# Two adaLN blocks on eight cores: pairwise routing, one scan for two states, the split on GpSimd, another load order

## The chip, the cores and the metric

The kernel runs on all 8 cores of one Trainium2 chip. Each core computes one of the eight sequences (1,024 tokens of 128 features), with its own copy of the weights; no core waits for another. The metric is the device time of the slowest core in microseconds (us). Engines are named as in the profile: PE is TensorE, DVE is VectorE, ACT is ScalarE, POOL is GpSimd, SP is the engine that issues the DMAs here.

## The reference, cut to what matters

Two blocks follow each other, each with a mixer and an expert layer, each under a layer norm with a scale and a shift from a conditioning vector, and each added back to `x` with a gate.

The mixer of both blocks is a selective state space model with 16 states per channel (256 channels in block 0, 128 in block 1):

```python
def step(h, inp):
    x_t, dt_t, B_t, C_t = inp
    dA = jnp.exp(dt_t[..., None] * A)
    h = dA * h + dt_t[..., None] * B_t[:, None, :] * x_t[..., None]
    y = jnp.einsum('bds,bs->bd', h, C_t)
```

Both expert layers have 8 experts, of which each token uses the two with the highest router logit, a tie going to the lower number. In block 0 the weights are the two softmax probabilities over all eight, and a ninth, shared expert is added with a sigmoid gate:

```python
topw, topi = jax.lax.top_k(probs, K)
combine = jnp.zeros((n, E)).at[jnp.arange(n)[:, None], topi].add(topw)
```

## The kernel before, in words

**Tiling.** The recurrence is laid out with channel and state on the partitions: a tile has 32 channels times 4 states on 128 partitions, for two such groups of states beside each other (`i` = 0, 1), over a chunk of up to 256 time steps. Block 0 has 4 chunks of 256 steps with 16 tiles each (64 tiles). Block 1 has 5 chunks of 128, 256, 256, 256 and 128 steps with 8 tiles each (40 tiles, of which 16 have half the width).

**A tile of block 0.** SP spreads `dt` and `dt*x` over the state partitions by DMA (`dt_rep`, `dtx_rep`). ACT makes `da = exp(dt*A)` in two instructions (L968). DVE makes `u = dtx_rep * b_rep` (`product`, L1161) into PSUM; `b_rep` lies in PSUM as well, as PE writes it. DVE then runs the recurrence as two `tensor_tensor_scan` instructions of 256 elements (`scan0`, L1176), one per `i`, each starting from a `[P,1]` column `carry0` of the chunk before. Their inputs are `da0` in SBUF and `u` in PSUM, their output `h` is in SBUF. POOL multiplies `h` with `c_rep` in one instruction of 512 elements (`hc`, L839), and PE sums over the states (`sums0`, L1510). ACT copies the last columns of `h` into `carry0` for the next chunk (L1066).

**A tile of block 1.** Here POOL makes the product, into `u1` in SBUF (`u1`, L860), ACT writes `da` into the PSUM buffers that block 0 no longer uses (`u` and `b_rep`, L986), and DVE runs two scans (`scan1`, L1192) with one input in PSUM and one in SBUF. The sum over states is PE's directly (L1523).

**Routing.** For each chunk DVE runs a chain of small instructions (`route`, from L1321 to L1346): 18 for block 0, 17 for block 1, on 16 elements per partition (8 where the chunk has one tile of tokens). It finds the maximum, its place, masks it, finds the second, and makes the weights. Each instruction waits for the one before. ACT makes `exp` of the logits (`ex`, L995). In block 0, four more DVE instructions per chunk (`split`, L1225 to L1228) cut the weights into three bfloat16 parts for PE.

**The rest of DVE's work**: layer norm statistics (L1129, L1136), `hw0` and `hws` (products of the expert activations with the weights, L1237, L1252), residual additions (L1208), and in block 1 `mix1`, 64 instructions of 128x128 that add up the eight experts (L1293).

**Order.** Every engine runs a list in a fixed order that is written out in `PLANNED` (a position for each step, by engine). An engine waits for semaphores at the head of its list, and what is behind waits too. `BANKS` tells which of the 4 PSUM banks of `mm` each PE result takes, `KEEP_WARM` how many dummy matmuls with the identity PE runs ahead of each (L1369). SP's loads stand in the order `rows`, `first`, `mix0`, `x`, `conv0`, `moe0`, `blk1`, `low`, `x_rest`, `mods`.

Of the kernel before, what the change touches and what calls it, by code (L numbers as in the profile page):

```python
# [18 lines left out]
ALU = mybir.AluOpType  # L19
# [3 lines left out]
P = 128  # L23
# [16 lines left out]
GATE_MIN = 0.25  # L40
EPS = 1e-5
CW = 256
BANK = 512
WARM = 12
MB = 4
# [13 lines left out]
UB = 2  # L59
DP0, DP1 = 6, 4  # L60
HP = 4
SP0, SP1 = 8, 6
UP = 3
PARTS = 3
NSPLIT = 4
NR0, NR1 = 18, 17
BELOW = -1e30
# [26 lines left out]
def tasks():  # L94
# [12 lines left out]
    for name in ("x", "first", "conv0", "rows", "mix0", "x_rest", "mods", "low", "moe0", "blk1"):  # L107
# [3 lines left out]
    put("pe", "warm_up", "mods_a", "mods_b", "gate_rows", "low_rank")  # L111
    put("dve", "mods_a", "mods_b", "neg_a", "gates")
    for pos in range(4):
        for c in range(N1 if pos == 3 else N0):
            for engine, names in (("dve", "stats aggr"), ("pool", "var_eps rstd shift"), ("act", "norm hT"), ("pe", "xnT")):
                for name in names.split():
                    order[engine].append((name, (pos, c)))
# [10 lines left out]
    each("dve", "scan0", NP0, 2)  # L128
# [6 lines left out]
    each("dve", "split", N0, NSPLIT)  # L135
# [9 lines left out]
    each("dve", "scan1", NP1, 2)  # L145
# [7 lines left out]
    for f in range(2):  # L153
        for c in range(N1 if f else N0):
# [10 lines left out]
        "load": (3, 1, 4, 0, 2, 8, 9, 7, 5, 6),  # L165
# [38 lines left out]
        "low_rank": (7,),  # L204
        "norm": (2, 11, 12, 14, 87, 149, 205, 258, 125, 177, 232, 291, 264, 313, 365, 367, 371),
# [33 lines left out]
    },  # L239
    "dve": {  # L240
        "mods_a": (2,),
        "mods_b": (10,),
        "neg_a": (3,),
        "gates": (12,),
        "stats": (0, 4, 6, 7, 71, 155, 242, 331, 137, 214, 300, 398, 338, 423, 486, 497, 520),
        "aggr": (1, 5, 8, 9, 72, 156, 243, 332, 138, 215, 302, 399, 339, 424, 487, 498, 521),
        "dt0": (11, 46, 73, 148),
        "ygate0": (67, 151, 236, 324),
        "residual0": (70, 154, 241, 330),
        "shared": (128, 210, 296, 394),  # L250
        "hws": (132, 211, 297, 395),
        "residual_moe0": (136, 213, 299, 397),
        "product": (13, 14, 17, 20, 23, 26, 29, 32, 35, 38, 41, 44, 48, 51, 54, 57, 60, 63, 66, 74, 77,
# [11 lines left out]
        "split": (99, 100, 101, 102, 184, 185, 186, 187, 268, 269, 270, 271, 366, 367, 368, 369),  # L265
# [83 lines left out]
def adaln_blocks(nc, x_in, w, out):  # L349
    order = plan()  # L350
    with ExitStack() as ctx:
# [1383 lines left out]
```

## Time and profile before

The median of three runs is 330.15 us (328.96 to 331.74). The profiled execution took 329.82 us, with a span of 328.0 us on core 0, the slowest; the eight spans lie between 321.8 and 328.0 us.

| engine | busy us | share | instructions |
|---|---|---|---|
| PE matmul | 273.7 | 83% | 1518 |
| DVE | 262.2 | 80% | 648 |
| ACT | 217.3 | 66% | 449 |
| POOL | 170.5 | 52% | 228 |

Busy time is the union of the instructions of an engine. PE's holds the dummy matmuls (L1369, 52.3 us), and its matmuls are pipelined, so that 83% is not PE at its peak. DVE's busy share is low in the first tenth of the span, where weights and inputs are loaded, and nine tenths from there on. The granted TensorE clock of core 0 is 0.794 of full speed in the mean.

### The profile page before, as it was taken

What the parts mean: (1) busy time and instruction counts of PE and PEld (TensorE: products, weight loads), DVE (VectorE), ACT (ScalarE), POOL (GpSimd) and SP (SyncE); (2) the same over time, 40 slices, a digit from 0 to 9 for tenths busy, and PEclk for the clock granted to TensorE, in tenths of its full rate; (3) what the DMA queues carried; (4) which work ended last, traced back from release to release, by engine and by line L of the source; (5) the groups of instructions that cost most, each with busy time, mean ns of one, the idle gap of its engine ahead of it and who ended that gap; (6) DMA issues with size and microseconds to landing.
All of it is one profiled execution on the core that took longest, in us unless ns stands there. A gap on an engine that the chain in (4) does not pass through costs nothing. (4 is left out here: it accounts for less than half of the span.)

```text
span 328.0 us, 5225 instructions; the slowest of 8 cores (321.8 to 328.0 us)
## 1 busy us (share of the span) xinstructions
PE 273.7 (83%) x1518; PEld 191.9 (59%) x1518; DVE 262.2 (80%) x648; ACT 217.3 (66%) x449; POOL 170.5 (52%) x228
## 2 busy tenths in 40 slices
PE   7799997989988699999698977558798878478792
PEld 7568764548746467786567664336576663256430
DVE  1022499995989985899998899996999989998876
ACT  3415999685778766998875799198898865362200
POOL 7552865863444473555566246696156656583000
PEclk9697885786886656888868887599999979756968
DMA  7932812372730017330002400004300262000000
GB/s 140 300 124 87 203 30 71 85 175 66 173 85 0 6 34 207 86 93 2 1 0 56 141 0 2 0 0 120 77 2 1 50 181 72 16 1 3 0 16 24
DMA packets 20238, 22.40 MB, mean 68 GB/s; under 512 B 2505, under 2 KB 18289, under 8 KB 20082
## 3 DMA queue, kind: packets, MB, share of 16 engines
q1 hardware_dynamic: 20210, 22.07, 26.1%
q8 instruction: 12, 0.20, 0.2%
q14 instruction: 16, 0.13, 0.1%
HBM read 8.76 MB, written 0.72 MB: 29 GB/s over the span
## 5 line engine op out<-in xcount | busy, mean ns | idle before, releaser
L839 POOL TENSOR_TENSOR sums<-h,c_rep 128x512 f32<-128x512 f32 x64 | 81.2, 1272 | 63.3 <-DVE h L1176 58.4
L1176 DVE TENSOR_TENSOR_SCAN h<-da,carry,u 128x256 f32<-128x256 f32 x96 | 66.6, 733 | 0.3
L968 ACT ACTIVATE da<-dt_rep,pack_mix 128x256 f32<-128x256 f32 x128 | 56.0, 500 | 1.9 <-DVE h L1176 1.4
L1369 PE MATMUL mm<-ident 128*128 128x128 f32 x320 | 52.3, 320 | 2.6 <-DVE x L1293 2.4
L1369 PEld LDWEIGHTS mm<-ident 128*128 128x128 f32 x320 | 47.8, 229 | 7.4 <-issue 3.5
L1161 DVE TENSOR_TENSOR u<-dtx_rep,b_rep 128x512 f32<-128x512 f32 x64 | 44.1, 692 | 5.7 <-DMA dtx_rep<-dtx 2.4
L878 ACT ACT_TABLE_LOAD x26 | 33.4, 1283 | 0.5
L860 POOL TENSOR_TENSOR u<-dtx_rep,dt_rep 128x512 f32<-128x512 f32 x16 | 20.5, 1286 | 21.4 <-DVE sums L1192 21.4
L1510 PE MATMUL mm<-sums,state_sum 128*32 128x256 f32 x256 | 24.5, 513 | 7.2 <-POOL sums L839 7.2
L1588 PE MATMUL mm<-pack_moe,hw 128*128 128x128 f32 x144 | 24.5, 328 | 4.9 <-DVE hw L1252 3.1
L900 ACT ACTIVATE xn<-x,shift,rstd 128x128 f32<-128x128 f32 x32 | 14.0, 486 | 20.8 <-POOL shift L814 20.8
L1588 PEld LDWEIGHTS mm<-pack_moe,hw 128*128 128x128 f32 x144 | 22.2, 234 | 9.6 <-DVE hw L1237 4.3
L1564 PE MATMUL mm<-hB,pack_moe 128*128 128x256 f32 x80 | 24.7, 440 | 3.6 <-ACT h_act L1016 1.9
L860 POOL TENSOR_TENSOR u<-rep 128x256 f32<-128x256 f32 (+1 forms) x24 | 21.4, 918 | 5.5 <-DVE sums L1192 4.7
L1129 DVE BATCH_NORM_STATS2 stats<-x 128x6 f32<-128x128 f32 x32 | 7.7, 284 | 18.4 <-DMA x<-in_x 18.0
L1293 DVE SCALAR_TENSOR_TENSOR x<-mm,comb,x 128x128 f32<-128x128 f32 x64 | 19.9, 344 | 3.1 <-PE mm L1660 1.9
L1176 DVE TENSOR_TENSOR_SCAN h<-da,u 128x256 f32<-128x256 f32 x32 | 20.2, 672 | 2.1 <-ACT da L968 1.9
L1564 PEld LDWEIGHTS mm<-hB,pack_moe 128*128 128x128 f32 x80 | 15.4, 213 | 8.2 <-ACT h_act L1016 3.0
L1660 PE MATMUL mm<-pack_blk,hB 128*128 128x512 f32 x32 | 18.9, 711 | 1.3 <-DVE x L1293 0.7
L1192 DVE TENSOR_TENSOR_SCAN sums<-b_rep,carry,u 128x256 f32<-128x256 f32 (+1 forms) x32 | 20.0, 666 | 0.0
L1192 DVE TENSOR_TENSOR_SCAN sums<-u,carry 128x256 f32<-128x256 f32 (+1 forms) x32 | 19.7, 663 | 0.0
L1443 PE MATMUL mm<-hA,w_conv 128*128 128x256 f32 x64 | 19.1, 451 | 0.0
(180 smaller groups left out, 499.4 us busy)
## 6 DMA issues: line engine op xcount, KB each, us to landing
dt_rep<-dt SPq DMA_DIRECT2D x32, 128.0 KB, 2.6
dtx_rep<-dtx SPq DMA_DIRECT2D x32, 128.0 KB, 2.6
c_rep<-rows SPq DMA_DIRECT2D x4, 512.0 KB, 4.1
dt_rep<-ddx SPq DMA_DIRECT2D x16, 128.0 KB, 3.1
pack_moe<-in_moe SPq DMA_DIRECT2D x1, 1216.0 KB, 11.3
rep<-ddx SPq DMA_DIRECT2D x16, 64.0 KB, 2.1
dtx_rep<-rows SPq DMA_DIRECT2D x2, 512.0 KB, 4.4
rep<-ddx SPq DMA_DIRECT2D x8, 128.0 KB, 2.8
```

Of the source, the lines that this page charges most:

```text
L839: pool.tensor_tensor(sums0[:, p % SP0, :, 0:n], h[:, p % HP, :, 0:n], v, ALU.mult).then_inc(s_hc, 1)
L860: pool.tensor_tensor(u1[:, q % UP, :, 0:n], b_rows, dtx_k.unsqueeze(1).to_broadcast([P, 2, n]), ALU.mult).then_inc(s_u1, 1)
L878: act.preload_act_table_set("natural_log_exp_and_others")
L968: ins = act.activation(da0[:, p % DP0, i, 0:n], dt_rep[:, c % 2, n * k:n * k + n], ACT.Exp, scale=a0[:, k, s:s + 1])
L1161: dve.tensor_tensor(u[:, p % UB, :, 0:n], dtx_rep[:, c % 2, n * k:n * k + n].unsqueeze(1).to_broadcast([P, 2, n]), b_rep[:, ip, :, 0:n], A ...
L1176: ins = dve.tensor_tensor_scan(h[:, p % HP, i, 0:n], da0[:, p % DP0, i, 0:n], u[:, p % UB, i, 0:n], carry0[:, ring, i:i + 1] if c else 0.0 ...
L1192: ins = dve.tensor_tensor_scan(sums1[:, q % SP1, i, 0:n], da1(q)[:, i, 0:n], u1[:, q % UP, i, 0:n], carry1[:, ring, i:i + 1] if c else 0.0 ...
L1293: ins = dve.scalar_tensor_tensor(out=x[:, i, :], in0=bank_of("expert1", c, hh, i - v.start)[:, D * e:D * e + D], scalar=comb1[:, i, ee:ee ...
L1369: pe.matmul(mm[:, b, 0:P], ident[:], ident[:], start=True, stop=True)
L1510: ins = pe.matmul(v[R * k:R * k + R, CW * m:CW * m + n], state_sum[:], sums0[:, (KPH * b + k) % SP0, i, 0:n], start=False, stop=(ip == IP ...
L1564: ins = pe.matmul(v[:, CW * k:CW * k + n], w1[:, 2 * j + k, :], hB[:, A0[c]:A0[c] + n], start=True, stop=True)
L1588: ins = pe.matmul(acc[:, D * i:D * i + D], src[:, P * i:P * i + P], w2[:, e, :], start=(e == 0 and i == 0), stop=(e == NE), skip_group_che ...
```

## The change

- **Scan.** `da`, `h`, `sums` and `u` become rings in SBUF whose slots have 514 columns: a reset column in front of each of the two states' 256. The column of `da` is zero, so the state starts anew from the column of `u`, which holds zero or the carry. One scan of 514 elements (257 for the narrow chunks) replaces two of 256. `u` and `da` of both blocks now lie in SBUF; PSUM gets 6 banks for `mm` in place of 4. The rings have 8 slots for `da`, 6 for `h`, 8 for `sums`, 4 for `u`, shared by both blocks.
- **Carry.** POOL copies two tiles' carries into the reset columns (`uc0`, 24 times, `uc1`, 20 times), after ACT has made `carry0` or `carry1`.
- **Routing.** 12 instructions for block 0 and 10 for block 1: for every pair of experts whether the other's logit is at least as high and whether it is higher (64 comparisons a token, 128 elements per partition and instruction), a mask for ties, a maximum, a sum that gives each expert's place, and the weights of those on places 0 and 1. ACT takes the exponential with the negated maximum as bias and sums it up, one instruction a tile of tokens.
- **Split** runs on POOL, the first layer norm's `var_eps` and `neg_mean` on DVE.
- **Loads** in the order `first`, `x`, `conv0`, `mix0`, `rows`, `x_rest`, `mods`, `low`, `blk1`, `moe0`; `x_rest` waits for `conv0` to land.
- **PE** runs 14 more dummy matmuls behind `mods_a`; those of `KEEP_WARM` go from 160 to 191. All lists of `PLANNED` are new. On DVE's, most products and scans of block 0 still alternate; in places four products stand ahead of four scans.

```diff
-MB = 4
+MB = 6
+SEG = CW + 1
-UB = 2
-DP0, DP1 = 6, 4
-HP = 4
-SP0, SP1 = 8, 6
-UP = 3
+DP = 8
+HP = 6
+SP = 8
+UP = 4
-NR0, NR1 = 18, 17
+NR0, NR1 = 12, 10
...
+        da = sb("da", [P, DP, 2 * SEG])
+        h = sb("h", [P, HP, 2 * SEG])
+        sums = sb("sums", [P, SP, 2 * SEG])
+        u = sb("u", [P, UP, 2 * SEG])
-        u = ps("u", [P, UB, 2, CW])
...
+        def run_of(tile, slots, at, n):
+            return tile[:, at % slots, 0:2 * SEG] if n == CW else tile[:, at % slots, SEG - n:SEG + n + 1]
...
+            def uc0(j):
+                p = PC0 + 2 * j
+                scanned(pool, p + 2 - UP)
+                pool.wait_ge(s_carry0, j + 1)
+                pool.tensor_copy(heads(u, UP, p), carry0[:, p % PC0:p % PC0 + 2, :]).then_inc(s_uc0, 1)
...
-                ins = dve.tensor_tensor_scan(h[:, p % HP, i, 0:n], da0[:, p % DP0, i, 0:n], u[:, p % UB, i, 0:n],
-                                             carry0[:, ring, i:i + 1] if c else 0.0, ALU.mult, ALU.add)
+                if c:
+                    dve.wait_ge(s_uc0, ((c - 1) * PC0 + ring) // 2 + 1)
+                dve.tensor_tensor_scan(run_of(h, HP, p, n), run_of(da, DP, p, n), run_of(u, UP, p, n), 0.0, ALU.mult, ALU.add
+                                       ).then_inc(s_scan0, 1)
...
-                ins = dve.tensor_tensor_scan(sums1[:, q % SP1, i, 0:n], da1(q)[:, i, 0:n], u1[:, q % UP, i, 0:n],
-                                             carry1[:, ring, i:i + 1] if c else 0.0, ALU.mult, ALU.add)
+                dve.tensor_tensor_scan(run_of(sums, SP, NP0 + q, n), run_of(da, DP, NP0 + q, n), run_of(u, UP, NP0 + q, n),
+                                       carry1[:, q % PH, 0:1] if n < CW and q >= PH else 0.0, ALU.mult, ALU.add).then_inc(s_scan1, 1)
...
+                elif j == 2:
+                    ins = dve.tensor_tensor(behind, other, own, ALU.is_ge)
+                elif j == 3:
+                    ins = dve.tensor_tensor(above, other, own, ALU.is_gt)
+                elif j == 4:
+                    ins = dve.tensor_tensor(behind, behind, tie[:].unsqueeze(1).to_broadcast([P, n, NE, NE]), ALU.mult)
+                elif j == 5:
+                    ins = dve.tensor_tensor(behind, behind, above, ALU.max)
+                elif j == 6:
+                    ins = dve.tensor_reduce(place[:, f, v, :], behind, AX.X, ALU.add)
+                elif j == 7:
+                    ins = dve.reciprocal(total[:, f, v], total[:, f, v])
+                elif j == 8:
+                    ins = dve.scalar_tensor_tensor(out=pick[:, f, v, :], in0=place[:, f, v, :], scalar=TOP - 0.5,
+                                                   in1=ex[:, f, v, :], op0=ALU.is_lt, op1=ALU.mult)
```

## Rows read from the trace of the kernel before

**Rows 1.** Windows: start, end us; length, each engine's busy us and instruction count; clock, DMA.

```profile
0.00:36.20 36.20, 31.95 (x136) 26.14 (x137) 6.41 (x27) 15.23 (x26) 19.44 (x63) 0.81 0.62 166
...
264.90:309.40 44.50, 32.91 (x199) 21.84 (x198) 40.99 (x142) 19.37 (x59) 20.94 (x30) 0.77 0.13 33
```

**Rows 2.** Groups by line, the scans: out<-in, shapes, count | busy us, mean ns | idle before.

```profile
L1176 DVE TENSOR_TENSOR_SCAN h<-da,carry,u 128x256 f32<-128x256 f32 x96 | 66.6, 733 | 0.3
L1176 DVE TENSOR_TENSOR_SCAN h<-da,u 128x256 f32<-128x256 f32 x32 | 20.2, 672 | 2.1 <-ACT da L968 1.9 <-ACT carry L1066 0.2
L1192 DVE TENSOR_TENSOR_SCAN sums<-b_rep,carry,u 128x256 f32<-128x256 f32 (+1 forms) x32 | 20.0, 666 | 0.0
L1192 DVE TENSOR_TENSOR_SCAN sums<-u,carry 128x256 f32<-128x256 f32 (+1 forms) x32 | 19.7, 663 | 0.0
L1192 DVE TENSOR_TENSOR_SCAN sums<-u 128x128 f32<-128x128 f32 x8 | 2.9, 406 | 0.2 <-POOL u L860 0.2
L1192 DVE TENSOR_TENSOR_SCAN sums<-b_rep,u 128x128 f32<-128x128 f32 x8 | 2.8, 404 | 0.0
```

**Rows 3.** Timeline, a tile of block 0: start us, us, instruction, idle before.

```profile
95.32 0.70 DVE L1161 TENSOR_TENSOR u<-dtx_rep,b_rep 128x512 f32<-128x512 f32 x1
95.93 1.38 DVE L1176 TENSOR_TENSOR_SCAN h<-da,carry,u 128x256 f32<-128x256 f32 x2
...
97.39 1.27 POOL L839 TENSOR_TENSOR sums<-h,c_rep 128x512 f32<-128x512 f32 x1 [0.82 <-DVE h L1176]
```

**Rows 4.** Groups by line and form, GpSimd's.

```profile
L839 POOL TENSOR_TENSOR sums<-h,c_rep 128x512 f32<-128x512 f32 x64 | 81.2, 1272 | 63.3 <-DVE h L1176 58.4 <-PE mm L1510 2.8 <-issue 1.9
L860 POOL TENSOR_TENSOR u<-dtx_rep,dt_rep 128x512 f32<-128x512 f32 x16 | 20.5, 1286 | 21.4 <-DVE sums L1192 21.4
L860 POOL TENSOR_TENSOR u<-rep 128x256 f32<-128x256 f32 x16 | 11.4, 739 | 1.9 <-DVE sums L1192 1.1 <-DMA rep<-rows 0.6
...
L800 POOL TENSOR_SCALAR var_eps<-mean_var 128x2 f32<-128x2 f32 x15 | 3.4, 224 | 15.2 <-DVE mean_var L1136 14.7
```

**Rows 5.** Timeline, small VectorE instructions while GpSimd runs, in two places.

```profile
85.38 1.27 POOL L839 TENSOR_TENSOR sums<-h,c_rep 128x512 f32<-128x512 f32 x1 [0.51 <-DVE h L1176]
...
85.61 0.17 DVE L1326 TENSOR_TENSOR lgs<-mm,mx 128x16 f32<-128x16 f32 x1
85.81 0.87 DVE L1330 SCALAR_TENSOR_TENSOR pick<-lgs,rev 128x16 f32<-128x16 f32 x1
...
233.30 1.30 POOL L860 TENSOR_TENSOR u<-dtx_rep,dt_rep 128x512 f32<-128x512 f32 x1 [5.41 <-DVE sums L1192]
...
233.44 1.18 DVE L1335 TENSOR_TENSOR pick<-lgs,mx 128x8 f32<-128x8 f32 x1
```

**Rows 6.** Groups by line and form, VectorE's instructions on 128x512 while GpSimd is idle.

```profile
L1113 DVE SCALAR_TENSOR_TENSOR gates<-sums,gates 128x512 f32<-128x512 f32 x1 | 0.7, 693 | 0.0
L1108 DVE SCALAR_TENSOR_TENSOR gates<-sums,mm 128x512 f32<-128x512 f32 x1 | 0.7, 687 | 0.0
```

**Rows 7.** Groups by line and form, small VectorE instructions.

```profile
L1208 DVE TENSOR_TENSOR x<-x,mm 128x128 f32<-128x128 f32 x4 | 1.1, 285 | 0.8 <-PE mm L1652 0.8
...
L1336 DVE TENSOR_TENSOR pick<-pick,rev 128x16 f32<-128x16 f32 x7 | 1.2, 175 | 0.2
...
L1225 DVE CAST comb_parts<-comb 128x18 bf16<-128x18 f32 x4 | 0.7, 178 | 0.1
```

**Rows 8.** Timeline of the first 40 us, what the first scan waits for.

```profile
11.23 2.78 POOL L757 TENSOR_TENSOR w_conv<-sums 128x256 f32<-128x256 f32 x4 [1.18 <-DMA sums<-in_spread]
...
29.35 0.16 DVE L1093 COPY mods<-mm 128x6 f32<-128x6 f32 x1 [7.73 <-PE mm L1401]
...
36.24 1.29 DVE L1161 TENSOR_TENSOR u<-dtx_rep,b_rep 128x512 f32<-128x512 f32 x2 [2.37 <-DMA dtx_rep<-dtx]
...
39.42 1.26 DVE L1176 TENSOR_TENSOR_SCAN h<-da,u 128x256 f32<-128x256 f32 x2 [1.89 <-ACT da L968]
```

**Rows 9.** Waits of VectorE, 36.2 to 226.4 us: us in total, times, longest.

```profile
DVE y L1203 <- PE mm L1510: 6.1, 3, 2.8
```

More of the change, by code:

```diff
@@ L40 @@
 GATE_MIN = 0.25
+TOP = 2
 EPS = 1e-5
@@ L105, in each @@
                 order[engine].append((name, tuple(int(k) for k in n)))
-    for name in ("x", "first", "conv0", "rows", "mix0", "x_rest", "mods", "low", "moe0", "blk1"):
+    for name in ("first", "x", "conv0", "mix0", "rows", "x_rest", "mods", "low", "blk1", "moe0"):
         order["sp"].append(("load", (name,)))
@@ L114, in tasks @@
         for c in range(N1 if pos == 3 else N0):
-            for engine, names in (("dve", "stats aggr"), ("pool", "var_eps rstd shift"), ("act", "norm hT"), ("pe", "xnT")):
+            small = (("dve", "stats aggr"), ("pool", "var_eps rstd shift")) if pos else (("dve", "stats aggr var_eps"), ("pool", "rstd shift"))
+            for engine, names in small + (("act", "norm hT"), ("pe", "xnT")):
                 for name in names.split():
@@ L127, in tasks @@
     each("act", "exp0", NP0, 2)
-    each("dve", "scan0", NP0, 2)
+    each("dve", "scan0", NP0)
+    each("pool", "uc0", (N0 - 1) * PC0 // 2)
     each("act", "carry0", (N0 - 1) * PC0 // 2)
@@ L144, in tasks @@
     each("act", "exp1", NP1, 2)
-    each("dve", "scan1", NP1, 2)
+    each("dve", "scan1", NP1)
+    each("pool", "uc1", NP1 // 2)
     each("act", "carry1", (N1 - 1) * PH // 2)
@@ L239 @@
+        "cmat": (160, 203, 275, 316, 328),
[8 rows of a table added]
     },
     "dve": {
[L241 to L250, printed above, removed]
@@ new lines @@
+        "aggr": (1, 6, 10, 12, 62, 115, 178, 234, 118, 158, 217, 281, 255, 295, 321, 343, 375),
+        "var_eps": (2, 7, 11, 13),
+        "dt0": (14, 42, 57, 119),
+        "ygate0": (56, 108, 173, 229),
+        "residual0": (60, 113, 176, 232),
+        "shared": (110, 151, 210, 264),
+        "hws": (112, 152, 212, 277),
+        "residual_moe0": (116, 155, 215, 279),
+        "product": (17, 19, 21, 23, 25, 26, 27, 28, 33, 34, 35, 36, 38, 40, 43, 45, 50, 51, 52, 53, 55,
[19 rows of a table added]
+        "route": (70, 71, 72, 73, 74, 75, 76, 77, 78, 79, 80, 81, 124, 125, 126, 127, 128, 129, 130,
[5 rows of a table added]
@@ L475, in adaln_blocks, with halves_of, seg, ends @@
         w_e1 = part("w_e1").rearrange("p (e d) -> p e d", d=D)
-        u = ps("u", [P, UB, 2, CW])
         b_rep = ps("b_rep", [P, IP, 2, CW])
         mm = ps("mm", [P, MB, BANK])
-        def da1(q):
-            return b_rep[:, q % DP1] if q % DP1 < IP else u[:, q % DP1 - IP]
+        def halves_of(tile, slot, n):
+            return tile[:, slot, SEG - n - 1:SEG + n + 1].rearrange("p s (i t) -> p s i t", i=2)
+        def seg(tile, slots, at, n):
+            return halves_of(tile, slice(at % slots, at % slots + 1), n)[:, 0, :, 1:]
+        def ends(tile, slots, at, n):
+            return halves_of(tile, slice(at % slots, at % slots + 2), n)[:, :, :, n]
+        def heads(tile, slots, at):
+            return halves_of(tile, slice(at % slots, at % slots + 2), CW)[:, :, :, 0]
+        def run_of(tile, slots, at, n):
+            return tile[:, at % slots, 0:2 * SEG] if n == CW else tile[:, at % slots, SEG - n:SEG + n + 1]
+        def scanned(engine, at):
+            if 0 < at <= NP0:
+                engine.wait_ge(s_scan0, at)
+            elif at > NP0:
+                engine.wait_ge(s_scan1, at - NP0)
         def by_two(v, width):
@@ L830, in hc @@
                 pool.wait_ge(s_scan0, p + 1)
-                wait(pool, s_sum0, (p - SP0) // KPH + 1 if p >= SP0 else 0)
+                wait(pool, s_sum0, (p - SP) // KPH + 1 if p >= SP else 0)
                 if p == 0:
@@ L993, in ex_ @@
                 v = tiles_of(*((A1, E1) if f else (A0, E0)), c)
[L994 to L995 removed]
+                act.wait_ge(s_route[f], (NR1 if f else NR0) * c + 2)
+                for k in range(v.start, v.stop):
+                    ins = act.activation(ex[:, f, k, :], lgs[:, f, k, 0:NE], ACT.Exp, bias=neg_mx[:, f, k:k + 1],
+                                         accum_out=total[:, f, k:k + 1])
+                ins.then_inc(s_ex[f], 1)
                 if f == 0:
[L997 to L999 removed]
+                    act.activation(sg[:, v], lgs[:, 0, v, NE], ACT.Exp, scale=-1.0).then_inc(s_ex[f], 1)
             def combT0(c):
@@ L1070, in carry1_ @@
                 act.wait_ge(s_scan1, q + 2)
-                act.copy(carry1[:, q % PH:q % PH + 2, :], sums1[:, q % SP1:q % SP1 + 2, :, n - 1]
-                                ).then_inc(s_carry1, 1)
+                if j == 0:
+                    act.wait_ge(s_const, N_CONST)
+                wait(act, s_uc1, j + 1)
+                act.copy(carry1[:, q % PH:q % PH + 2, :], ends(sums, SP, NP0 + q, n)).then_inc(s_carry1, 1)
             run(act, "act", {"silu_c": silu_c_, "neg_a": neg_a, "low_rank": low_rank, "norm": norm, "hT": hT,
@@ L1137, in aggr, with var_eps_ @@
                 ins.then_inc(s_aggr[pos], 1)
+            def var_eps_(pos, c):
+                v = span(pos, c)
+                dve.wait_ge(s_aggr[pos], c + 1)
+                dve.tensor_scalar(var_eps[:, pos, v], mean_var[:, pos, v, 1], EPS, None, ALU.add).then_inc(s_vareps, 1)
+                dve.tensor_scalar(neg_mean[:, pos, v], mean_var[:, pos, v, 0], -1.0, None, ALU.mult).then_inc(s_vareps, 1)
             def dt0(c):
@@ L1311, in route, with after @@
+                l = lgs[:, f, v, 0:NE]
+                done_before = (NR1 if f else NR0) * c
+                behind, above = (beats[:, f, k, 0:n] for k in range(2))
+                other = l.unsqueeze(2).to_broadcast([P, n, NE, NE])
+                own = l.unsqueeze(3).to_broadcast([P, n, NE, NE])
+                def after(k):
+                    dve.wait_ge(s_route[f], done_before + k + 1)
                 if j == 0:
                     dve.wait_ge(s_lg[f], c + 1)
+                    if f == 0:
+                        ins = dve.tensor_copy(lgs[:, 0, v, :], lg)
+                    else:
+                        if c == 0:
+                            dve.wait_ge(s_blk1_ld, 64)
+                        ins = dve.tensor_tensor(l, lg, gate_b1[:].unsqueeze(1).to_broadcast([P, n, NE]), ALU.add)
+                elif j == 1:
+                    after(0)
+                    ins = dve.tensor_reduce(neg_mx[:, f, v], l, AX.X, ALU.max, negate=True)
+                elif j == 2:
[3 more added lines that the diff above has]
+                elif j == 4:
@@ L1382, in warm_up, with warm_more @@
                 for _ in range(WARM):
-                    pe.matmul(u[:, 0, 0, 0:P], ident[:], ident[:], start=True, stop=True)
+                    pe.matmul(b_rep[:, 0, 0, 0:P], ident[:], ident[:], start=True, stop=True)
+            def warm_more():
+                for _ in range(WARM_MORE):
+                    pe.matmul(b_rep[:, 1, 0, 0:P], ident[:], ident[:], start=True, stop=True)
             def mods_a():
```

354 lines of the change are left out of this document (169 added, 185 removed), and 143 rows, old and new, of tables (KEEP_WARM, PLANNED).

## The prediction

> **What bounds the kernel now.** I read the windows first: in them VectorE is the engine that is never free. Before 36.2 us it works 6.4 us, as weights and inputs come in; from there to the last scan it is busy nine tenths of every stretch, 41.0 of 44.5 us in the stretch shown, while GpSimd is busy half of it [rows 1]. The groups by line then say with what: the scans take 66.6 + 20.2 us in block 0 and 20.0 + 19.7 + 2.9 + 2.8 = 45.4 us in block 1 [rows 2]. GpSimd's 64 products with `c_rep` stand 63.3 us idle for the scan ahead of them [rows 4]. So a microsecond less on VectorE is a microsecond less of the span, if nothing new holds VectorE. Whether something does is what the rest turns on, and the timeline answers it better than the sums: it shows two instructions of two engines beside each other.
>
> **What VectorE has less to do.** *Scans.* A scan of 256 elements from a constant takes 672 ns, one of 128 takes 405 ns [rows 2]: (672 - 405) / 128 = 2.09 ns an element and 138 ns fixed. 514 elements are then 138 + 514 x 2.09 = 1.21 us, 257 are 0.67 us. Block 0: 64 x 1.21 = 77.4 against 86.8, block 1: 24 x 1.21 + 16 x 0.67 = 39.8 against 45.4. Together -15.0 us. Both operands in SBUF do not change the rate by themselves: 128x512 from two SBUF tiles took 693 ns and with one in PSUM 687 ns, with GpSimd idle at both [rows 6]. The Trainium skill ("VectorE: DVE Perf Modes", the section on the TRN2 errata) gives an instruction from SBUF 58 fixed cycles and one from PSUM 120. By it the 104 scans would gain some 65 ns each, 7 us in all, as an estimate from that page; the two rows show nothing of this, and the sum leaves it out.
>
> *Routing.* Successive small instructions start 0.20 us apart (85.61 to 85.81 [rows 5]). 18 become 12 and 17 become 10, but five of the new ones have 128 elements: by 285 ns for 128 and 175 ns for 16 elements [rows 7] that is 0.11 us more each, 0.6 us a chunk. Block 0: 4 x (18 x 0.2 - 12 x 0.2 - 0.6) = 2.4, block 1: 5 x (17 x 0.2 - 10 x 0.2 - 0.6) = 4.0. -6.4 us. ACT's `exp` with its sum is one instruction more a chunk, on an engine that is 66% busy, and DVE asks for it seven steps on: nothing. *Split.* 16 instructions of 0.2 us leave VectorE [rows 7]: -3.2 us. On GpSimd they stand behind its long instructions, and PE, ACT and `hw0` wait for them; VectorE has two to eleven scans with their products to run before it comes to `hw0` (4 us at the least), so nothing again, at most 1 us a chunk. *PSUM banks.* VectorE waits 6.1 us for PE's sums over states [rows 9]. Six banks in place of four, and a VectorE that comes later, take away part of its waits for PE, 0 to 8 us: -5. The 45 more dummy matmuls fall into PE's own waits; if not, they eat part of this.
>
> *Start.* The first scan starts at 39.42 us. Ahead of it stand `conv0`, which GpSimd got at 11.23, then PE and ACT, `dt0` on DVE behind `mods_b` at 29.35, the spread by DMA that ends DVE's wait at 36.24, and ACT, whose exponentials come 1.9 us later than that product [rows 8]. Now `conv0` is issued third with no large load ahead of it, `mods` ahead of the two largest, `dt0` ahead of `mods_b`, and ACT's exponentials ahead of the other chunks' work. The 1.9 us and about 4 us of the load: -6. Bounds: -12, and +3, as GpSimd's `w_conv1` stands ahead of `dtx0` and waits for `blk1`, which SP now issues ninth, behind a wait for `conv0`.
>
> The gains come to 15.0 + 6.4 + 3.2 + 5 + 6 = 35.6 us.
>
> **What holds VectorE.** Before, every long VectorE instruction had at most one tensor input in SBUF: `product` has `b_rep` in PSUM, `scan0` has `u` there, `scan1` has `da` there. None of them is slower beside GpSimd. The change gives the scan two SBUF inputs. The only instructions of before that have two and run beside GpSimd are small ones of the routing, and these are held: at 85.81 one that takes 0.17 lasted 0.87 us and ended at 86.68, when GpSimd's product, started at 85.38, had ended at 86.65; its neighbour at 85.61 with one input in PSUM took 0.17 beside the same GpSimd instruction. At 233.44 one lasted 1.18 us, to 234.62, with GpSimd's from 233.30 to 234.60 [rows 5]. There are five such cases in the trace, and in each VectorE's ends within 0.03 us of the end of GpSimd's. I take it that the scan is held in the same way. The Trainium skill ("SBUF — State Buffer", section "Who interferes with whom") says so outright: a VectorE instruction with two SBUF inputs and a GpSimd instruction that reads SBUF exclude each other for a whole instruction, whichever comes second waiting. The trace agrees for VectorE waiting; no row shows GpSimd waiting.
>
> *Block 0.* GpSimd starts `hc` 0.08 us after its scan ends and takes 1.27; the next product starts 0.61 before the next scan [rows 3]. With the end of a scan at 0, `hc` holds from 0.08 to 1.35. The next scan would have ended at 1.73 (0.61 - 0.09 of overlap + 1.21). Held to 1.35 it has its 1.07 us of elements still to do, and ends at 2.44 (1.35 + 1.07 + 0.02): +0.71 us; if its fixed part follows too, +0.83. In the new list 30 of the 64 scans have one product in front and nothing else, 10 have nothing (there the `hc` has to come in between two scans): 40 x 0.71 = 28.4. The other 24 mostly have enough other work in front to cover `hc`. At the three routings among them the first comparison meets a running `hc`, about 1 us each: 3. The copies of carries (44, at most 224 ns as the small GpSimd rows [rows 4]) lengthen GpSimd's turn: 2.6. Block 0: 34 us.
>
> *Block 1.* GpSimd makes `u` (1.29 us wide, 0.74 narrow [rows 4]), at most four tiles ahead. 26 of the 40 scans have no other work in front. By my count of the stretches of other VectorE work in the new list, 13 of 24 wide and 4 of 16 narrow products fit under them. The rest, 11 x (1.29 + 0.08) + 12 x (0.74 + 0.08) = 24.9, stands in VectorE's way if GpSimd is held by a scan as well; if GpSimd is never held it starts under a scan and costs about half, 12.5. No row decides, and I take 20, a little above the middle, since the five held cases are of the excluding kind. Five routings at 0.5 and the copies: 4.5. Block 1: 24.5 us.
>
> **Sum.** 329.8 (the profiled execution, 0.3 under the median) - 35.6 + 34 + 24.5 = 352.7, so 353 us.
>
> **Rivals.** *A, the scan isn't held* (faster). It takes an element every 2.09 ns, half the pace of the 512 elements in 693 ns, and might leave the port free or be served between GpSimd's reads; no row shows a long instruction with two SBUF inputs beside a busy GpSimd. Then 329.8 - 35.6 = 294.2, and 3 more, as GpSimd's 1.29 us for a wide `u` is then longer than a scan's 1.14 of pace: 297 us. Against it stand the five cases. What decides is whether scans that start under a GpSimd product last 1.2 us or up to 2.4. Chance 0.17.
> *B, held, but little of it counts.* GpSimd's long work is 81.2 + 20.5 + 11.4 + eight more wide products, 10, = 123 us [rows 4]. VectorE has 262.2 - 6.4 [rows 1] - 132.2 [rows 2] = 123.6 us of work behind the start that isn't scans, a part of it behind the last scan. If rings of six and four tiles let GpSimd do most of it under that, 30 us of waits are left in place of 58.5: 324 us, about as before. For it speaks the new list, where four products stand ahead of four scans; against it that most tiles still alternate, so there is no backlog for GpSimd to work off. Chance 0.13.
> *C, as summed,* slower: 0.70. The price of the mechanism is 0.71 a tile in block 0 against 0.15 gained a tile; it decides for slower from some 36 us of waits on. Its own range is 338 (waits of 43 us) to 372 (0.83 a tile, block 1 in full, the start late).
>
> **Range and chances.** 322 to 372 holds B for the most part and C but for its ends; A lies outside. A measurement of this kernel can tell 1%, 3.3 us, from no change. Faster by over 1%: A 0.17, half of B 0.06 and a little of C 0.02, 0.25. Within 1%: 0.06. Slower: 0.69.
>
> **What would show it.** In the changed kernel's groups by line the scan of 514 should have a mean well over 1.21 us, near 1.6 to 1.9, with its longest near 2.4, and those long ones should end 1.07 us after a GpSimd product does. If its mean is 1.2, A holds. If GpSimd's products last longer than 1.29 us, GpSimd is held too and block 1 costs the full amount. VectorE's busy time should rise to about 290 us though it has less to do. The routing should be some 2.4 to 4 us a chunk, with the comparisons held up to 1.3 us where GpSimd is busy. The first scan should start near 33 us. The prediction fails if the scans are not held, or if the waits fall under VectorE's waits for others.

## The result, and the profile after

The changed kernel is slower: 351.6 us in the median of four runs (350.9 to 354.5), against 330.4 us (329.0 to 331.7) of the kernel before beside it, a ratio of 1.066 with a 95% interval of 1.058 to 1.074. Forecast were 353 us and a range of 322 to 372. The profiled execution took 350.88 us, with a span of 349.2 us on core 2. Some executions of a kernel run slower whatever the kernel; ratios here compare the fast ones alone, while the medians in microseconds are over all.

The page of the changed kernel: span, busy time by engine, and the chain of work that ended last by engine.

```profile
span 349.2 us, 5365 instructions; the slowest of 8 cores (342.2 to 349.2 us)
...
PE 274.7 (79%) x1608; PEld 198.4 (57%) x1608; DVE 278.0 (80%) x477; ACT 205.8 (59%) x460; POOL 228.5 (65%) x276
...
DVE 17%; POOL 17%; PE 16%; issue 8%; ACT 3%; DMA 1%; SPq 1%; DVEq 0%; POOLq 0%; ACTq 0%
```

VectorE has 171 instructions fewer than before and is busy 15.8 us longer (278.0 against 262.2 us). GpSimd, with 48 instructions more, is busy 58 us longer. Both engines' instructions got slower; so the rows to read are mean durations by form, of the changed kernel:

```profile
L1255 DVE TENSOR_TENSOR_SCAN h<-da,u 128x514 f32<-128x514 f32 x64 | 100.5, 1582 | 0.5 <-DVE u L1240 0.2
L1270 DVE TENSOR_TENSOR_SCAN sums<-da,u 128x514 f32<-128x514 f32 x24 | 39.3, 1677 | 4.5 <-POOL u L928 2.5 <-ACT carry L1143 2.1
L1270 DVE TENSOR_TENSOR_SCAN sums<-da,carry,u 128x257 f32<-128x257 f32 x8 | 7.1, 929 | 1.1 <-POOL u L928 1.1
L1270 DVE TENSOR_TENSOR_SCAN sums<-da,u 128x257 f32<-128x257 f32 x8 | 6.8, 895 | 1.3 <-POOL u L893 1.3
L1391 DVE TENSOR_TENSOR beats<-beats,tie 128x128 f32<-128x128 f32 x7 | 5.0, 715 | 0.0
L1386 DVE TENSOR_TENSOR beats<-lgs 128x128 f32<-128x128 f32 x7 | 4.0, 576 | 0.0
L1384 DVE TENSOR_TENSOR beats<-lgs 128x128 f32<-128x128 f32 x7 | 4.0, 573 | 0.0
...
L879 POOL TENSOR_TENSOR sums<-h,c_rep 128x512 f32<-128x512 f32 x64 | 87.5, 1374 | 21.1 <-DVE h L1255 16.9 <-issue 2.7 <-DMA c_rep<-rows 1.2
L928 POOL TENSOR_TENSOR u<-dtx_rep,dt_rep 128x512 f32<-128x512 f32 x16 | 23.6, 1504 | 1.5 <-issue 1.5
L928 POOL TENSOR_TENSOR u<-rep 128x256 f32<-128x256 f32 x16 | 14.9, 944 | 2.0 <-DVE h L1255 2.0
L886 POOL COPY u<-carry 128x4 f32<-128x4 f32 x24 | 14.1, 587 | 13.0 <-DVE h L1255 13.0
```

The scan of 514 has a mean of 1.58 us in block 0 and 1.68 us in block 1, where its elements ask for 1.21. Summed over all 104 scans that is 64 x 1.582 + 24 x 1.677 + 8 x 0.929 + 8 x 0.895 = 156.1 us, against 117.2 us by the prediction's rates: 38.9 us of holds (time by which an instruction lasts longer than its elements ask for), 23.8 in block 0 and 15.0 in block 1. The comparisons of the routing add 7 x (0.573 + 0.576 + 0.715 - 3 x 0.285) = 7.1 us, 6.6 of them in block 0. On GpSimd `u` takes 1.50 us where it took 1.29 [rows 4], and a copy of 4 numbers a partition 0.59 in the mean, 0.19 where nothing holds it.

Three places of the timeline show how (start in us, duration). First a lone product in front of a scan, then scans behind one another, then the first scan of all:

```profile
46.47 1.18 POOL L879 TENSOR_TENSOR sums<-h,c_rep 128x512 f32<-128x512 f32 x1 [1.22 <-DMA c_rep<-rows]
46.95 1.78 DVE L1255 TENSOR_TENSOR_SCAN h<-da,u 128x514 f32<-128x514 f32 x1
...
57.29 6.14 POOL L879 TENSOR_TENSOR sums<-h,c_rep 128x512 f32<-128x512 f32 x3 [2.60 <-DVE h L1255]
55.98 6.46 DVE L1255 TENSOR_TENSOR_SCAN h<-da,u 128x514 f32<-128x514 f32 x4 [0.19 <-DVE u L1240]
...
39.64 2.34 POOL L831 TENSOR_TENSOR pack_blk<-pack_blk,gates 128x1024 f32<-128x1024 f32 x1
41.95 0.71 POOL L814 TENSOR_TENSOR pack_mix<-pack_mix,gates 128x256 f32<-128x256 f32 x1
42.63 2.62 POOL L820 TENSOR_TENSOR pack_moe<-pack_moe,gates 128x1152 f32<-128x1152 f32 x1
39.44 6.90 DVE L1255 TENSOR_TENSOR_SCAN h<-da,u 128x514 f32<-128x514 f32 x1
```

One scan and one product out of the middle of the second place:

```profile
58.25 2.14 DVE L1255 TENSOR_TENSOR_SCAN h<-da,u 128x514 f32<-128x514 f32 x1
59.27 2.09 POOL L879 TENSOR_TENSOR sums<-h,c_rep 128x512 f32<-128x512 f32 x1
```

At 46.47 the product ends at 47.65 and the scan at 48.73, 1.08 us later: it did its elements only once the product was over. At 57.29 three products lie beside four scans. Alone a scan is 1.2 and a product 1.18 us. Here the first two scans still take 1.2 each, and then each engine waits for the other's instruction in turn: the last two scans take 2.1 each and the products 2.05. At 39.44 the scan waits through three of GpSimd's folds, which follow one another without a gap, and takes 6.90 us.

The whole trace agrees. Of the 88 wide scans 46 last over 0.1 us longer than 1.21, and every one of these ends 1.07 to 1.10 us after one of GpSimd's instructions does, which is the time of 514 elements at 2.09 ns.

### The profile page after: what moved, and what is told of

Its sections match the earlier page's. It is cut to its first block, busy times and chain, and to the rows that moved or that the text cites. A ratio compares the mean times of both kernels' runs of the same rounds, so it can differ in the third digit from the quotient of the medians.

```text
span 349.2 us, 5365 instructions; the slowest of 8 cores (342.2 to 349.2 us)
## 1 busy us (share of the span) xinstructions
PE 274.7 (79%) x1608; PEld 198.4 (57%) x1608; DVE 278.0 (80%) x477; ACT 205.8 (59%) x460; POOL 228.5 (65%) x276
## 4 chain that ended last, share of the span: by engine, by line
DVE 17%; POOL 17%; PE 16%; issue 8%; ACT 3%; DMA 1%; SPq 1%; DVEq 0%; POOLq 0%; ACTq 0%
POOL u L928 5%; DVE h L1255 4%; DVE sums L1270 3%; POOL sums L879 3%; DVE x L1353 3%; PE mm L1655 3%; PE mm L1631 3%; POOL rstd L849 2%; PE mm L1727 2%; POOL u L893 2%; PE mm L1577 2%; DMA dt_rep<-ddx 1%; POOL var_eps L837 1%; DVE u L1240 1%; PE mm L1612 1%
## 5 line engine op out<-in xcount | busy, mean ns | idle before, releaser
L879 POOL TENSOR_TENSOR sums<-h,c_rep 128x512 f32<-128x512 f32 x64 | 87.5, 1374 | 21.1 <-DVE h L1255 16.9
L1255 DVE TENSOR_TENSOR_SCAN h<-da,u 128x514 f32<-128x514 f32 x64 | 100.5, 1582 | 0.5 <-DVE u L1240 0.2
L1432 PE MATMUL mm<-ident 128*128 128x128 f32 x382 | 57.4, 303 | 2.6 <-DVE dt L1220 1.7
L1270 DVE TENSOR_TENSOR_SCAN sums<-da,u 128x514 f32<-128x514 f32 (+1 forms) x32 | 46.1, 1481 | 5.8 <-POOL u L928 2.5
L928 POOL TENSOR_TENSOR u<-rep 128x256 f32<-128x256 f32 (+1 forms) x24 | 26.8, 1129 | 4.5 <-issue 2.5
L1590 PE MATMUL mm<-sums,state_sum 128*32 128x256 f32 (+1 forms) x160 | 12.5, 449 | 19.3 <-DVE sums L1270 19.3
L886 POOL COPY u<-carry 128x4 f32<-128x4 f32 x24 | 14.1, 587 | 13.0 <-DVE h L1255 13.0
L1051 ACT ACTIVATE da<-rep,pack_mix 128x128 f32<-128x128 f32 (+1 forms) x48 | 17.6, 427 | 4.9 <-DVE h L1255 4.4
L1497 PE MATMUL mm<-ident,xn 128*128 128x128 f32 x32 | 8.3, 350 | 15.4 <-ACT xn L968 15.4
L1577 PEld LDWEIGHTS mm<-sums,state_sum 128*32 128x32 f32 x256 | 7.9, 122 | 20.5 <-POOL sums L879 14.1
```

The source lines that it names most:

```text
L879: pool.tensor_tensor(seg(sums, SP, p, n), seg(h, HP, p, n), v, ALU.mult).then_inc(s_hc, 1)
L928: pool.tensor_tensor(seg(u, UP, NP0 + q, n), b_rows, dtx_k.unsqueeze(1).to_broadcast([P, 2, n]), ALU.mult).then_inc(s_u1, 1)
L1255: dve.tensor_tensor_scan(run_of(h, HP, p, n), run_of(da, DP, p, n), run_of(u, UP, p, n), 0.0, ALU.mult, ALU.add).then_inc(s_scan0, 1)
L1270: dve.tensor_tensor_scan(run_of(sums, SP, NP0 + q, n), run_of(da, DP, NP0 + q, n), run_of(u, UP, NP0 + q, n), carry1[:, q % PH, 0:1] if n ...
L1432: pe.matmul(mm[:, b, 0:P], ident[:], ident[:], start=True, stop=True)
L1577: ins = pe.matmul(v[R * k:R * k + R, CW * m:CW * m + n], state_sum[:], seg(sums, SP, KPH * b + k, n)[:, i], start=False, stop=(ip == IP - ...
```

## The experiments

**1. The port without the change.** ("The port" is short here for what the prediction takes from rows 5: a VectorE instruction with two inputs in SBUF and a GpSimd instruction that reads SBUF do not run at once.) The kernel before, where only block 0's `u` moves from PSUM into two slots of SBUF, so that its scans have two SBUF inputs.

```diff
-                dve.tensor_tensor(u[:, p % UB, :, 0:n],
+                dve.tensor_tensor(sums1[:, SP1 - UB + p % UB, :, 0:n],
-                ... tensor_tensor_scan(h[...], da0[...], u[:, p % UB, i, 0:n],
+                ... tensor_tensor_scan(h[...], da0[...], sums1[:, SP1 - UB + p % UB, i, 0:n],
```

> The kernel before with one thing changed: block 0's `u` lies in SBUF (in two slots of `sums1` that are free until block 1) in place of PSUM, so that each scan of block 0 has two inputs in SBUF; same instructions, same order. Theory 'port' (a VectorE instruction with two SBUF inputs and a GpSimd instruction that reads SBUF exclude each other): the first scan of a tile, 0.67 us long, is held under GpSimd's product and ends 0.7 us later on some 45 of 64 tiles; its mean goes from 0.7 to over 1.0 us, GpSimd's products stay 1.27 or get longer, and the time is 352 us (345 to 362). Theory 'no hold' (operands in SBUF cost nothing, the changed kernel is slow for its order or for GpSimd's added work): 330 us, scans unchanged.

Measured: 355.5 us, ratio 1.074 (1.068 to 1.080). The move of one operand costs 25 us, more than the whole change. Groups by form and the timeline of a tile:

```profile
L1176 DVE TENSOR_TENSOR_SCAN h<-da,carry,sums 128x256 f32<-128x256 f32 x96 | 85.6, 927 | 0.3
L1176 DVE TENSOR_TENSOR_SCAN h<-da,sums 128x256 f32<-128x256 f32 x32 | 30.9, 1001 | 1.5 <-ACT da L968 1.5
...
44.46 1.27 POOL L839 TENSOR_TENSOR sums<-h,c_rep 128x512 f32<-128x512 f32 x1 [1.21 <-DVE h L1176]
45.09 1.77 DVE L1176 TENSOR_TENSOR_SCAN h<-da,sums 128x256 f32<-128x256 f32 x2
```

The two means are 927 and 1001 ns where before they were 733 and 672 [rows 2]; block 1's scans, untouched, keep their length. The two scans of this tile, which has no carry, take 1.77 us together, where such a pair took 1.26 before [rows 8]. Of the 128 scans 50 last over 0.1 us longer than before, and each of these ends 0.54 to 0.56 us after one of GpSimd's instructions, the time of 256 elements at 2.09 ns.

**2. GpSimd writes, but reads nothing.** The changed kernel and, as a control, the kernel before, each with GpSimd's 104 long products replaced by two memsets each (2 x 0.53 us for 1.27); the products themselves are left out.

```diff
-                pool.tensor_tensor(seg(sums, SP, p, n), seg(h, HP, p, n), v, ALU.mult).then_inc(s_hc, 1)
+                pool.memset(seg(sums, SP, p, n), 0.0).then_inc(s_low_pe, 1)
+                ...
+                pool.memset(seg(sums, SP, p, n), 0.0).then_inc(s_hc, 1)
```

> The changed kernel, in which each of GpSimd's long products (64 of block 0, 40 of block 1) is replaced by two memsets of the same slot one behind the other: GpSimd is as busy, at the same places, but reads nothing; the products are left out. Theory 'port': no scan is held by them, mean of a 514 scan 1.2 to 1.25 us in place of 1.58 and 1.68, routing comparisons unheld, time 300 us (294 to 310). Theory 'GpSimd is late' (its added work and its latency hold VectorE through the semaphores): 340 to 352 us. Theory 'any GpSimd access counts' (writes hold the scan too): above 335 us with scans of 1.5 us.

> The control for the run above: the kernel before with the same replacement of GpSimd's 104 long products by two memsets each; the products are left out. All theories: near the kernel before, 325 to 331 us, as GpSimd isn't what VectorE waits for; by 'port' 2 to 4 us less, for the five held routing instructions. The difference of the two write-only runs is what the change gains without the port; my prediction's terms make it 35.6 us, by their sum without the start 30.

Measured: the changed kernel 319.2 us, ratio 0.960 (0.952 to 0.968); the control 328.7 us, ratio 0.991 (0.987 to 0.994). The changed kernel was run again later, beside two more:

> The write-only kernel with one scan a tile again, on the same chip and between the same runs of the kernel before as the one with two scans below. Expected as it was: 317 to 320, ratio 0.96.

Measured: 317.7 us, ratio 0.961 (0.955 to 0.967). So the reading of the long products costs the changed kernel 1.066 - 0.961 = 0.105, 35 us give or take 3, and the kernel before 3 us. VectorE's busy time falls by 278.0 - 241.1 = 36.9 us with it, nearly one for one, and all of it on the scans and the comparisons. Not all of the 35 us need come from there: PE is busy 6.7 us less (268.0 against 274.7), at a granted clock of 0.84 to 0.87 against 0.80 to 0.83, and no run separates the two. The expectation of 300 us for the changed kernel missed by 19; what that says is in experiment 4 and in the account below. GpSimd's smaller instructions still read: the scans of block 0 keep a mean of 1.325 us here, 7 us of holds in all, 5.7 of them in the first. A scan beside a memset, from the timeline of the write-only kernel:

```profile
100.01 1.22 DVE L1261 TENSOR_TENSOR_SCAN h<-da,u 128x514 f32<-128x514 f32 x1
100.14 0.53 POOL L883 MEMSET sums<- 128x512 f32 x1
```

The memset lies inside the scan, and both take their own time. The section of the Trainium skill that the prediction names on the port says that a GpSimd instruction that only writes does not contend; these rows agree ("SBUF — State Buffer", section "Who interferes with whom").

**3. Two scans a tile.** The changed kernel with its rings, its routing and its lists, but with the merged scan cut into two of 256 (128 in the narrow chunks).

```diff
-                dve.tensor_tensor_scan(run_of(h, HP, p, n), run_of(da, DP, p, n), run_of(u, UP, p, n), 0.0, ...)
+                for i in range(2):
+                    ins = dve.tensor_tensor_scan(seg(h, HP, p, n)[:, i], seg(da, DP, p, n)[:, i], seg(u, UP, p, n)[:, i],
+                                                 carry0[:, ring, i:i + 1] if c else 0.0, ...)
```

> The changed kernel with the merged scan alone undone: two scans of 256 (or 128) elements a tile, each with its carry as a column operand; everything else, SBUF operands and order included, as changed. A merged scan saves 0.17 us a tile by the rows of before (1.38 for a pair, 1.21 merged). Theory 'port': the holds stay, so 355 to 366 us (104 tiles at 0.05 to 0.17 more, 10 us, and GpSimd's turn can come between the halves). Theory 'the long scan is the trouble' (an instruction of 1.2 us keeps GpSimd and others waiting): faster than the changed kernel, below 348.

Measured: 370.8 us, ratio 1.122 (1.117 to 1.127), above what was expected. With GpSimd reading, merging saves 19 us, give or take 3. Groups by form:

```profile
L1256 DVE TENSOR_TENSOR_SCAN h<-da,carry,u 128x256 f32<-128x256 f32 x96 | 82.8, 905 | 0.1
L1273 DVE TENSOR_TENSOR_SCAN sums<-da,carry,u 128x256 f32<-128x256 f32 x48 | 44.6, 992 | 1.6 <-POOL u L928 1.6
L1256 DVE TENSOR_TENSOR_SCAN h<-da,u 128x256 f32<-128x256 f32 x32 | 35.7, 1170 | 0.1
```

The means are 0.905, 0.992 and 1.170 us, where a scan of 256 that nothing holds takes 0.67 to 0.73 [rows 2]. In sum the 176 wide scans are held for 96 x 0.905 + 48 x 0.992 + 32 x 1.170 - 144 x 0.733 - 32 x 0.672 = 45 us, against 35 of the 88 wide scans of the changed kernel. A GpSimd instruction can now come in between the two scans of a tile as well as in front of them: of the 104 tiles 54 have a held scan, 12 of them two, where the changed kernel has 53. VectorE is busy 302.1 us in place of 278.0, and by 10 us of the 24 that is for holds, by the rest for the scans' own length. The granted clock is lower too (0.78 to 0.81 against 0.80 to 0.83), and PE is busy 13 us longer; what each part has of the 19 us no run separates.

**4. The same, with GpSimd writing only.** Run twice, the second time on one chip with the write-only kernel of experiment 2.

> After, with GpSimd's 104 long products replaced by two memsets each (they write and read nothing; the products of h with c_rep and of dtx with b_rep are left out), and with each scan of 514 cut back into two of 256, as in the experiment with two scans before it. Nothing then excludes a scan for long, so what is left between this and the write-only kernel with one scan is what merging saves by its own length: 104 pairs, by the prediction's 0.138 us each 15 us, of a base of 317. If the merging is worth its busy time: 317 + 13 to 17 = 332, ratio about 1.00. If VectorE's waits for PE, ACT and GpSimd, which grew to 76 us in the write-only kernel, take up what a shorter scan frees: 317 + 3 to 8 = 322, ratio 0.97 to 0.98. With GpSimd reading, undoing the merging cost 19 us; if the difference here is 13 to 17, the port accounts for only a few microseconds of those 19, if it is 3 to 8, for most of them.

> The write-only kernel with two scans of 256, beside the one with one scan. The two medians so far lie within 1 us (320.0 and 319.2) with a spread of several, though VectorE is busy 13.6 us longer. If merging is worth nothing once VectorE's other waits take it up: within 3 us of the kernel beside it. If the closeness came of the spread: 8 us or more above it.

Measured: 320.0 us (too few executions for a ratio), then 319.0 us, ratio 0.958 (0.949 to 0.966), against 0.961 (0.955 to 0.967) with one scan. Without GpSimd's long reads, merging saves nothing that these runs can tell: -1 us give or take 3, though it takes away 14.3 us of VectorE's busy time. Pages of the two, one scan a tile, then two:

```profile
span 315.9 us, 5469 instructions; the slowest of 8 cores (309.1 to 315.9 us)
...
PE 268.0 (85%) x1608; PEld 195.4 (62%) x1608; DVE 241.1 (76%) x477; ACT 204.2 (65%) x460; POOL 180.4 (57%) x380
...
PE 45%; POOL 16%; DVE 13%; issue 9%; ACT 8%; DMA 5%; SPq 2%; DVEq 0%; POOLq 0%; ACTq 0%
```

```profile
span 319.1 us, 5573 instructions; the slowest of 8 cores (309.7 to 319.1 us)
...
PE 271.0 (85%) x1608; PEld 196.4 (62%) x1608; DVE 255.4 (80%) x581; ACT 204.3 (64%) x460; POOL 169.5 (53%) x380
```

VectorE's idle time (span less busy time) is 63.7 us with two scans and 74.8 with one. Most of what merging frees, 11 of 14 us, turns into waiting, and in the chain that ended last VectorE has 13%, PE 45%. So what a shorter VectorE list is worth depends on the kernel it stands in: where GpSimd's reads hold VectorE up, 24 us less of VectorE's time bring 19, and here 14 bring nothing.

**5. Fewer dummy matmuls**, in the write-only kernel with one scan.

```diff
-WARM_MORE = 14
+WARM_MORE = 0
-KEEP_WARM = (... 191 in all)
+KEEP_WARM = (... each at most 11, 159 in all)
```

> The write-only kernel with one scan a tile and as few dummy matmuls as before: none behind mods_a in place of 14, and each entry of KEEP_WARM at most 11, in sum 159 in place of 191. VectorE waits in the write-only kernel for PE more than before. The prediction put the 45 dummy matmuls into PE's own waits. If that holds: 317 to 320, ratio 0.96. If they stand in front of results that VectorE waits for, at 0.3 us each up to 13 us: 306 to 316, ratio 0.93 to 0.955. If instead they keep the clock up: 320 to 326, ratio 0.97 to 0.985, and a granted clock under the other's.

Measured: 317.7 us, ratio 0.952 (0.943 to 0.961), against 0.961 (0.955 to 0.967). The intervals overlap: between 0 and 6 us of gain stay open, and only the third case of the expectation, 0.97 to 0.985, is out. PE is busy 6.6 us less (261.4 us).

**6. The other parts alone**, each put into the kernel before with its own order otherwise.

```diff
 routing:  -NR0, NR1 = 18, 17
           +NR0, NR1 = 12, 10      (and the pairwise instructions; `beats` lies over `gates`)
 split:    -each("dve", "split", N0, NSPLIT)
           +each("pool", "split", N0, NSPLIT)
 loads:    -"load": (3, 1, 4, 0, 2, 8, 9, 7, 5, 6),
           +"load": (1, 0, 2, 4, 3, 5, 6, 7, 9, 8),   (and `x_rest` waits for `conv0` to land)
```

> The kernel before with the pairwise routing alone (12 and 10 instructions in place of 18 and 17, at the places of the first of the old ones; the exponentials with bias and sum on ACT); scans, operands, split and loads as before. By the terms of the prediction VectorE has 6.4 us less to do: 324 us. Theory 'port': the comparisons have two inputs in SBUF and 128 elements, and are held in block 0's chunks and beside block 1's products, some 1 us a chunk on five or six of nine, so 326 to 329 us. Theory 'VectorE's time isn't what ends the wait' (PE and ACT take up what it gains): 330 us.

Measured: 322.4 us, ratio 0.975 (0.970 to 0.980), 8.2 us faster than before. This kernel is faster than the kernel before and than the changed one. VectorE is busy 252.9 us, 9.3 less than before. On most cores the granted clock is higher too, 0.87 to 0.89 where the kernel before has 0.79 to 0.87, so the 8.2 us need not be VectorE's alone. One group by form of it:

```profile
L1329 DVE TENSOR_TENSOR gates<-lgs 128x128 f32<-128x128 f32 x7 | 2.7, 389 | 0.0
```

The same comparison takes 573 ns in the changed kernel, and 285 where nothing holds it: here too the port takes a part, but less.

> The kernel before with the split of the weights on GpSimd alone (16 instructions, behind `hc` 19, 35, 51 and `dtx1` 2). Prediction's term: -3.2 us, 327 us. Rival: the small instructions last longer on GpSimd and stand behind a product of 1.27 us, PE's `combT0` and `cb` come later and `hw0` waits for them: 330 to 332 us.

Measured: 328.9 us, ratio 0.9955 (0.992 to 0.9985), 1.5 us faster (0.5 to 2.5), between the two cases of the expectation.

> The kernel before with the loads in the new order alone (`first`, `x`, `conv0`, `mix0`, `rows`, `x_rest` behind `conv0`, `mods`, `low`, `blk1`, `moe0`); all engines' lists as before. Prediction's term for the start was -6 us, of it about 4 for the load: 326 us with the first scan at 35 us. Rival: `conv0` isn't what the first scan waits for in the end, and `w_conv1` on GpSimd waits for `blk1` ahead of everything else: first scan at 39 us or later, 330 to 334 us.

Measured: 329.9 us, ratio 0.9985 (0.995 to 1.002), no difference. Timeline:

```profile
12.36 2.79 POOL L758 TENSOR_TENSOR w_conv<-sums 128x256 f32<-128x256 f32 x4
...
31.59 0.16 DVE L1094 COPY mods<-mm 128x6 f32<-128x6 f32 x1 [14.26 <-PE mm L1402]
...
41.45 1.26 DVE L1177 TENSOR_TENSOR_SCAN h<-da,u 128x256 f32<-128x256 f32 x2 [1.77 <-ACT da L969]
```

With this order but the old lists, `w_conv` starts 1.1 us later than before and `mods_b` 2.2 us later, and so does the first scan, by 2.0 us [rows 8]; the median does not show it.

> The kernel before with pairwise routing and the split on GpSimd together. If the two gains add up and nothing else binds: 321 to 325 us. If the split on GpSimd costs what it saves: as the routing alone. If the port or PE takes it all: 330 us.

Measured: 324.1 us, ratio 0.982 (0.977 to 0.987), no faster than the routing alone (0.975, 0.970 to 0.980): the two gains do not add, as both together would be 0.971. The cause stays open; the trace shows `hw` waiting 5.4 us for ACT and 3.3 for PE.

## Why the prediction came out, step by step

The forecast of 353 us holds, and the mechanism that decides it, that the scan is held, is shown. That the number is so close is luck. Two errors of about the same size cancelled, as VectorE's own time shows. By the terms of the sum it would have been busy 262.2 - 24.6 + 58.5 = 296.1 us and idle 65.8 - 11 = 54.8 (idle before, less the 5 for PSUM banks and the 6 for the start). In the trace it is busy 278.0 us, 18 less, of which 12 are waits counted too high, and idle 71.2, 16 more.

**The waits (58.5 us forecast, 46 us of holds measured, 35 us of time by experiment 2).** That the scan is held, and does its elements only after GpSimd's instruction, is shown: 1.07 us behind it was forecast, 1.08 measured, and experiments 1 and 2 give the effect alone and take it away alone. The holds on VectorE are 46.0 us (38.9 on scans, 7.1 on comparisons). Experiment 2 takes 36.9 us of VectorE's time away and gets about 35 us back, so little of it fell under other waits; the 9 us that it leaves were not taken away by any run. In block 0 the term was 34 us, for 23.8 on scans and 6.6 on comparisons, with 5.7 of these in the first scan, which the sum did not have. The price of a lone product was 0.71 us and is mostly 0.5 to 0.6: GpSimd's product on the new rings takes 1.18 us, not 1.27. And 33 of the 64 scans are held, not 40. In block 1 the term was 24.5, for 15.0 on scans and 0.5 on comparisons; VectorE's waits for `u` are another 3.6 us. The question left open there, whether GpSimd is held as well, is answered: `u` takes 1.50 us for 1.29 in the mean, and singly 1.26 to 1.32 in 18 of the wide ones and 2.2 in the other six. The Trainium skill ("SBUF — State Buffer", section "Who interferes with whom") says of such a pair that either waits for the other's whole instruction. The trace now agrees for both sides: 2.05 us a product beside scans, 1.18 without. The first scan goes beyond it: it waited for three instructions that started after it.

**The gains (35.6 us forecast, 10 measured).** Without GpSimd's long reads the change gives 0.961 / 0.991 = 0.970, 10 us, or up to 19 if the 9 us of holds still left there are all counted as its own. In these runs, then, the 21 us by which the changed kernel is slower are made up of 35 for the long reads, less the 3 that they cost the kernel before, less these 10. Term by term:

| term | forecast | measured | by |
|---|---|---|---|
| scans | 15.0 | -1, give or take 3, without GpSimd's long reads; 19 with them | experiments 4 and 3 |
| routing | 6.4 | 8.2 | 6 |
| split | 3.2 | 1.5 | 6 |
| PSUM banks | 5 | not alone; the waits rose | waits, below |
| start | 6 | 0 alone; with the rest the first scan ends 5.7 us later | 6, timeline |

The step that failed is the sentence "a microsecond less on VectorE is a microsecond less of the span, if nothing new holds VectorE". It held in the kernel before for the routing (9.3 us of VectorE's time for 8.2), and in the kernels where GpSimd's reads hold VectorE (36.9 for 35, 24 for 19). In the write-only kernel, where nothing new holds VectorE for long, it did not: 14.3 us of scans brought nothing, as VectorE then waits for PE and the other engines. The durations themselves were right; a scan of 514 that nothing holds takes 1.22 us (forecast 1.21). The two SBUF inputs make it no faster: in the write-only kernel with two scans, one of 128 elements takes 403 ns, and with one input in PSUM it took 406 and 404 ns [rows 2]:

```profile
L1279 DVE TENSOR_TENSOR_SCAN sums<-da,u 128x128 f32<-128x128 f32 x16 | 5.3, 403 | 0.0
```

By the figures of the Trainium skill ("VectorE: DVE Perf Modes", the section on the TRN2 errata) it would have been some 65 ns less, as an estimate. These rows do not show it, and the measurement decides.

*PSUM banks.* VectorE's waits, of the changed kernel:

```profile
DVE dt L1220 <- ACT dt L1023: 11.5, 1, 11.5
...
DVE y L1279 <- PE mm L1577: 9.2, 3, 7.5
...
DVE sums L1270 <- POOL u L928: 3.6, 5, 1.0
```

`y` waits 9.2 us for PE's sums where it waited 6.1 [rows 9], and VectorE's idle time went from 65.8 to 71.2 us. The 5 us did not come; what the six banks do by themselves no run shows.

*Start.* The first scan begins at 39.44 us, as before at 39.42 [rows 8], not at 33. `dt` has moved ahead of `mods_b`, but waits 11.5 us for ACT, which comes to `xs` only at 21.22 us, behind its layer norms (21.02 before). And the scan is then held 5.7 us by GpSimd's folds. Before, the first two scans took 1.26 us [rows 8] beside one of them:

```profile
38.25 2.62 POOL L783 TENSOR_TENSOR pack_moe<-pack_moe,gates 128x1152 f32<-128x1152 f32 x1
```

*Split.* A cast that takes 0.18 us on VectorE takes 0.20 on GpSimd alone and 1.03 to 1.10 beside a scan. What of the 3.2 us is left in the changed kernel no run shows.

**The rivals.** A, that a scan is not held, is out by experiment 1. B, that most of the waits are hidden, is out by experiment 2: 36.9 us less on VectorE gave 35 us. C's own range, 338 to 372, held. VectorE's busy time was forecast at 290 us and is 278.

**The expectations that missed.** For experiment 2 it was 300 us (measured 319.2): it took the 35.6 us of gains in full. For experiment 3 it was 355 to 366 (measured 370.8): it counted each scan's own length and left the holds as they were, and they rose by 10 us. For the routing it was 326 to 329 if the comparisons are held (measured 322.4): they are, but by 1.3 us in all, and VectorE's busy time fell by 9.3 us, not 6.4.

## What to carry to other kernels

Before a tensor is moved from PSUM into SBUF, count which long VectorE instructions then have two SBUF inputs, and look in the timeline at what GpSimd runs beside them: here one operand's place cost 25 us, more than any saving in instructions brought. Where such a pair can't be avoided, fewer and longer VectorE instructions can pay: merging saved 19 us while GpSimd's reads held VectorE up, and nothing once they were gone. A gain summed from an engine's busy time needs a second look at who is next: take the holds away in an experiment, as the write-only kernels here do, and see what is left of it.

## What had not been expected

- GpSimd's instructions that follow one another without a gap can keep the port: one scan waited through three that had all started after it, 6.90 us. Scans and products that both stood ready alternated, one for one (57.29 to 63.43 us).
- A small GpSimd instruction is held like a long one: the cast of 18 numbers a partition takes 1.08 us beside a scan and 0.20 alone, and the copies of the carries up to 1.2 us for 0.19.
- The same product on GpSimd took 1.27 us before and takes 1.18 us in the changed kernel where nothing holds it. The cause stays open.
